# Moving a kernel's small relays to the load queue, with row scores further ahead in the order

## The chip, the cores and the metric

The kernel runs on one core of one Trainium2 chip. The core has five engines with their own instruction streams: the matrix engine (PE, with PEld for its weight loads), VectorE (DVE), ScalarE (ACT), GpSimd (POOL) and SyncE (SP, which here only issues DMAs). They meet through semaphores. The metric is the device time of one execution in microseconds (us); lower is better. The kernel before takes 1952.12 us, the median of 3 runs (1952.05 to 1960.86).

## The reference

One graph-transformer layer on 16 batches of 512 nodes with 384 features, 8 heads of 48, and a feed-forward part of 1536:

```
q, k, v = split_heads(x @ wq + bq), ...(x @ wk + bk), ...(x @ wv + bv)
scores = einsum('bhqd,bhkd->bhqk', q, k) * 48**-0.5 + adj[:, None]
attn = softmax(scores, axis=-1)
x1 = rmsnorm(x + (attn @ v) @ wo + bo, alpha1, gamma1)
ff = silu(x1 @ w1 + b1) @ w2 + b2
out = layernorm(x + rmsnorm(x1 + ff, alpha2, gamma2))
```

All of it is float32. The kernel splits every operand into a high and a low part and adds three products of parts (or two, where that is enough).

## The kernel before, in words

There are two phases. The first does attention for all 16 batches and writes the contexts to DRAM; the second does the output projection, both norms and the feed-forward part.

In the first phase a batch has 8 heads (h) and 4 tiles (t) of 128 rows. For each head:

- `row_scores(b, h, t)`: one matmul into one of two banks `ps_r` (L1527). `row_maximum` on VectorE adds `adj` and reduces to the negated row maximum in `neg_max` (L1184).
- `relay_maximum(b, h)`: when all four maxima of the head are there, a DMA of 2 KB turns them into row 96 of `q_rows` (L861). Before, ScalarE issues it.
- `column_scores(b, h, t)`: two matmuls into bank `ps_c[t]` (L1539, L1541) give the transposed scores, from which row 96 has already taken the maximum. The first waits for the relay (`max_relayed`). `add_adj` on VectorE adds `adjT` (L1201).
- `exponent` (L843) and `probs_high` (L850) on ScalarE, `probs_low` on GpSimd (L686).
- `attend(b, h, t)`: two matmuls with the values (L1561), into a bank that `stage_context` (L190) empties for a store to `ctx_dram`.

Beside that each batch has six projections (`q0` to `q2`, `k0` to `k2`, nine matmuls each, L1498) and four value tiles (nine matmuls of 384 columns each). A projection's result is split by ScalarE (L818) and VectorE (L1167), stored to `qk_dram` (`store_projection`, L478) and loaded back with one head per stripe (`load_rows`, L490) in three groups: heads 0 and 1 from `q0`, `k0`; heads 2 to 4 from `q1`, `k1`; heads 5 to 7 from `q2`, `k2`. The projections `q0` to `q2`, `k0` and `k1` are made a batch ahead, as are the row scores of heads 0 and 1. The same tiles serve every batch, so a load waits until the old contents have been read.

Every engine's order is written out by hand, as a list of calls per batch: batch 0, a loop body (`batch`), and the last batch. Engines run strictly in that order. A call that waits stops everything behind it on its engine, and that holds for SyncE's list of stores and loads too (L540 to L575 are its loop body). The change replaces these lists.

In the second phase, its first batch splits the contexts of batch 1 after steps `CTX_AT` of the feed-forward loop (`context_high` L232, `context_low` L237) and projects them out (L285) from step 9 on.

Of the kernel before, what the change touches and what calls it, by code (L numbers as in the profile page):

```python
# [17 lines left out]
FP32 = mybir.dt.float32  # L18
FP32R = mybir.dt.float32r
ALU = mybir.AluOpType  # L20
# [5 lines left out]
DH = D // H  # L26
# [19 lines left out]
VECTOR_LOWS = [(3, 3), (4, 3), (5, 2), (6, 2), (6, 3), (7, 1), (7, 2), (7, 3)]  # L46
# [22 lines left out]
               "q0", "pv2", "k0", "pv3", "q1", "k1", "pv4", "pv5", "pv6", "q2"]  # L69
# [53 lines left out]
class Shared:  # L123
# [87 lines left out]
    def add_context(self, pool, b):  # L211
        pool.wait_ge(self.ctx_loaded, DMA * (b + CTX_LOADS))
        for k in range(KT):
            pool.tensor_tensor(self.ctx_raw[:, k, :], self.ctx_raw[:, k, :], self.ctx_raw[:, KT + 1 + k, :], ALU.add)\
                .then_inc(self.ctx_added, 1)

    def scale_context(self, pool, b):
        pool.wait_ge(self.sum_inverted, TT * (b + 1))
        for k in range(KT):
            pool.wait_ge(self.ctx_added, KT * b + k + 1)  # L220
            pool.tensor_tensor(self.ctx_raw[:, k, :], self.ctx_raw[:, k, :], self.inv_sum[:, :], ALU.mult)\
                .then_inc(self.ctx_divided, 1)

    def divide_context(self, pool, b):
        self.add_context(pool, b)
        self.scale_context(pool, b)
# [83 lines left out]
def attention_phase(nc, shared, x, xT, adj, adjT, wq, bqT, wk, bkT, wv, bvT, wo, bo, w1, b1T, alpha1, gamma1,  # L310
                    ctx_dram, qk_dram):
    ctx = ExitStack()
    with ctx:  # L313
# [133 lines left out]
        def _(sp):  # L447
# [44 lines left out]

            def load_w1(i):
# [33 lines left out]
            def batch(b):  # L527
# [11 lines left out]

                shared.store_context(sp, ctx_dram, b - 1, 6)  # L540
                context_piece(0)
                store_projection(b, "q", 2)
                load_xT(b + 1)
# [4 lines left out]
                load_rows(b, "k", 2)  # L548
                shared.store_context(sp, ctx_dram, b, 0)
                context_piece(2)  # L550
                shared.store_context(sp, ctx_dram, b, 1)
                context_piece(3)
                store_projection(b + 1, "q", 0)
# [23 lines left out]
            def last_batch():  # L577
# [5 lines left out]
                load_rows(LAST, "q", 2)  # L583
                shared.store_context(sp, ctx_dram, LAST - 1, 7)
                load_rows(LAST, "k", 2)
                load_w1(0)
# [3 lines left out]
                shared.store_context(sp, ctx_dram, LAST, 1)  # L590
                shared.store_context(sp, ctx_dram, LAST, 2)
                load_w1(1)
                load_w1(3)
                shared.store_context(sp, ctx_dram, LAST, 3)
                shared.store_context(sp, ctx_dram, LAST, 4)
                shared.store_context(sp, ctx_dram, LAST, 5)
                load_w1(5)
                load_second_context()
# [10 lines left out]
            load_weights(0, "k", wk, FIRST_COLS, w_first_loaded["k"])  # L609
            load_xT_piece(1)  # L610
            load_xT_piece(2)
            sp.dma_start(bk_c[:, :], bkT).then_inc(consts_loaded, DMA)
# [3 lines left out]
            load_adj(0, 0)  # L616
            load_weights(0, "k", wk, REST_COLS, w_loaded["k"])
            load_adj(0, 1)
            load_weights(1, "q", wq, REST_COLS, w_loaded["q"])
            load_adjT(0, 0)  # L620
            load_adj(0, 2)
            load_adj(0, 3)
# [3 lines left out]
            store_projection(0, "k", 0)  # L626
            stack_first("q", 1)
            store_projection(0, "q", 0)
            stack_first("k", 1)
            store_projection(0, "k", 1)  # L630
            load_adjT(0, 1)
            load_adjT(0, 2)
            store_projection(0, "q", 1)
            load_rows(0, "k", 1)
            load_rows(0, "q", 1)
            load_adjT(0, 3)
            load_xT(1)
            store_projection(0, "q", 2)
            store_projection(0, "k", 2)
            load_rows(0, "q", 2)  # L640
            load_rows(0, "k", 2)
            load_wo()
# [3 lines left out]
            shared.store_context(sp, ctx_dram, 0, 1)  # L646
            store_projection(1, "k", 0)
            load_adj(1, 0)
            shared.store_context(sp, ctx_dram, 0, 2)
            load_adj(1, 1)  # L650
            load_adj(1, 2)
            load_rows(1, "q", 0)
            load_rows(1, "k", 0)
            store_projection(1, "q", 1)
            store_projection(1, "k", 1)
            load_adj(1, 3)
            shared.store_context(sp, ctx_dram, 0, 3)
            load_rows(1, "q", 1)
# [3 lines left out]
            shared.store_context(sp, ctx_dram, 0, 5)  # L662
            load_adjT(1, 1)
            load_adjT(1, 2)
            load_adjT(1, 3)
# [8 lines left out]
        def _(pool):  # L674
# [43 lines left out]
            def batch(b):  # L718
# [3 lines left out]
                probs_low(b, 1, 0, 1)  # L722
                xT_low(b + 1, 0)
                probs_low(b, 1, 2)
# [3 lines left out]
                probs_low(b, 2, 0, 1, 2, 3)  # L728
                probs_low(b, 3, 0, 1, 2, 3)
                probs_low(b, 4, 0, 1, 2, 3)  # L730
                if last_but_one:
                    shared.scale_context(pool, 0)
                probs_low(b, 5, 0, 1, 2, 3)
                if last_but_two:
                    shared.add_context(pool, 0)
                probs_low(b, 6, 0, 1, 2, 3)
                probs_low(b, 7, 0, 1, 2, 3)

            def last_batch():
# [1638 lines left out]
```

## Time and profile before

| | |
|---|---|
| median of 3 runs | 1952.12 us |
| the profiled execution | 1956.29 us, span 1954.5 us |
| PE busy | 1877.4 us, 96% |
| DVE, ACT, POOL busy | 69%, 58%, 67% |
| DMA | 264.91 MB, 136 GB/s over the span |
| mean granted clock | 0.979 |

Busy time is the time in which an engine works on at least one instruction; for PE it is not time at peak. The granted clock is a share of 2.4 GHz, and in one moment it is 1.0 or 0.5. Times of rows are from the span's start. Batch b of the loop is taken from the first row score of its head 2 to that of the next batch: batch 1 starts at 97.3 us, batch 4 at 280.3, batch 15 at 959.6; the second phase starts at about 1030.

### The profile page before, as it was taken

What the parts mean: (1) busy time and instruction counts of PE and PEld (TensorE: products, weight loads), DVE (VectorE), ACT (ScalarE), POOL (GpSimd) and SP (SyncE); (2) the same over time, 40 slices, a digit from 0 to 9 for tenths busy, and PEclk for the clock granted to TensorE, in tenths of its full rate; (3) what the DMA queues carried; (4) which work ended last, traced back from release to release, by engine and by line L of the source; (5) the groups of instructions that cost most, each with busy time, mean ns of one, the idle gap of its engine ahead of it and who ended that gap; (6) DMA issues with size and microseconds to landing.
All of it is one profiled execution on the core that took longest, in us unless ns stands there. A gap on an engine that the chain in (4) does not pass through costs nothing. (4 is left out here: it accounts for less than half of the span.)

```text
span 1954.5 us, 35472 instructions
## 1 busy us (share of the span) xinstructions
PE 1877.4 (96%) x8800; PEld 1629.0 (83%) x8800; DVE 1356.4 (69%) x2599; ACT 1136.7 (58%) x2107; POOL 1319.0 (67%) x1289
## 2 busy tenths in 40 slices
PE   7899999999999999999988999999999999999998
PEld 5687777877778777887767999999999999999997
DVE  6787777777778777778796666556566655656644
ACT  3687777777778667877776443344444334444432
POOL 3777768777687667777776667676666677666743
PEclk8999999999999999999989999999999999999999
DMA  8756776667766686677825221122222112222011
GB/s 236 200 178 179 221 216 178 179 183 212 223 178 179 166 217 196 173 208 206 227 75 175 87 84 51 42 82 86 86 86 71 49 55 82 86 86 86 19 39 41
DMA packets 167513, 264.91 MB, mean 136 GB/s; under 512 B 31024, under 2 KB 60208, under 8 KB 167472
## 3 DMA queue, kind: packets, MB, share of 16 engines
q1 hardware_dynamic: 149040, 264.17, 45.3%
q10 hardware_dynamic: 18432, 0.27, 0.6%
q8 instruction: 16, 0.26, 0.1%
q14 instruction: 25, 0.20, 0.0%
HBM read 170.86 MB, written 92.27 MB: 135 GB/s over the span
## 5 line engine op out<-in xcount | busy, mean ns | idle before, releaser
L686 POOL TENSOR_TENSOR p_lo<-probs,p_hi 128x512 fp32r<-128x512 f32 x504 | 641.3, 1299 | 275.8 <-ACT p_hi L850 231.5
L1184 DVE CUSTOM_DVE_ANT_0 row_logits<-ps_r,adj_s 128x512 f32<-128x512 f32 x512 | 351.6, 687 | 149.3 <-PE ps_r L1527 110.0
L843 ACT ACTIVATE probs<-probs 128x512 f32<-128x512 f32 x512 | 312.2, 624 | 103.8 <-DVE probs L1201 99.8
L1201 DVE TENSOR_TENSOR probs<-ps_c,adjT_s 128x512 f32<-128x512 f32 x512 | 337.6, 684 | 47.1 <-issue 33.9
L850 ACT ACTIVATE p_hi<-probs 128x512 fp32r<-128x512 f32 x512 | 307.5, 622 | 61.7 <-DVE neg_max L1184 47.6
L2209 DVE TENSOR_TENSOR h_lo<-hidden,h_hi 128x512 fp32r<-128x512 f32 x192 | 171.2, 892 | 169.2 <-ACT h_hi L2113 169.1
L2320 PE MATMUL ps_y<-w_hi,h_hi 128*128 128x384 f32 x768 | 257.9, 336 | 0.0
L2320 PE MATMUL ps_y<-w_hi,h_lo 128*128 128x384 f32 x768 | 256.8, 334 | 0.0
L2320 PE MATMUL ps_y<-w_lo,h_hi 128*128 128x384 f32 x768 | 256.8, 334 | 0.0
L1539 PE MATMUL ps_c<-q_rows,k_rows 97*128 97x512 f32 x512 | 215.5, 421 | 38.6 <-DMA q_rows<-neg_max 37.7
L2274 PE MATMUL ps_h<-in_hi,weights_hi 128*128 128x512 f32 x576 | 225.7, 392 | 1.5 <-PEq L313 1.5
L1527 PE MATMUL ps_r<-k_rows,q_rows 96*128 96x512 f32 x512 | 213.8, 431 | 13.8 <-DMA q_rows<-qk_dram 4.2
L2274 PE MATMUL ps_h<-in_hi,weights_lo 128*128 128x512 f32 x576 | 225.2, 391 | 0.0
L2274 PE MATMUL ps_h<-in_lo,weights_hi 128*128 128x512 f32 x576 | 224.3, 389 | 0.0
L2105 ACT ACTIVATE hidden<-ps_h,b_c 128x512 f32<-128x512 f32 x192 | 131.8, 687 | 140.9 <-PE ps_h L2274 140.1
L1541 PE MATMUL ps_c<-q_rows,k_rows 96*128 96x512 f32 x512 | 212.4, 415 | 0.0
L1561 PE MATMUL ps_g<-p_hi,v_s 128*112 128x512 f32 x512 | 206.5, 403 | 2.5 <-DVE p_lo L1210 2.2
L1561 PE MATMUL ps_g<-p_lo,v_s 128*112 128x512 f32 x512 | 205.3, 401 | 0.0
L2091 ACT ACTIVATE squares<-y 128x384 bf16<-128x384 f32 x64 | 33.6, 524 | 289.3 <-DVE y L2156 289.3
L1527 PEld LDWEIGHTS ps_r<-k_rows,q_rows 96*128 96x128 f32 x512 | 156.2, 311 | 50.3 <-DVE neg_max L1184 13.6
L1539 PEld LDWEIGHTS ps_c<-q_rows,k_rows 97*128 97x128 f32 x512 | 102.2, 200 | 64.0 <-DMA q_rows<-neg_max 38.4
L2320 PEld LDWEIGHTS ps_y<-w_hi,h_hi 128*128 128x128 f32 x768 | 144.2, 188 | 0.0
(124 smaller groups left out, 3814.7 us busy)
## 6 DMA issues: line engine op xcount, KB each, us to landing
ctx_dram<-ctx_stage SPq DMA_DIRECT2D x128, 224.0 KB, 3.3
k_rows<-qk_dram SPq DMA_DIRECT2D x96, 288.0 KB, 5.9
ctx_raw<-ctx_dram SPq DMA_DIRECT2D x15, 1792.0 KB, 7.8
qk_dram<-weights_hi SPq DMA_DIRECT2D x47, 512.0 KB, 3.7
qk_dram<-weights_lo SPq DMA_DIRECT2D x47, 512.0 KB, 3.3
q_rows<-qk_dram SPq DMA_DIRECT2D x64, 288.0 KB, 5.3
adj_s<-in_adj SPq DMA_DIRECT2D x64, 256.0 KB, 4.6
adjT_s<-in_adjT SPq DMA_DIRECT2D x64, 256.0 KB, 5.8
```

The costliest lines, as they stand in the source:

```text
L686: pool.tensor_tensor(p_lo[:, h % 2, kt, :], probs[:, h % 2, kt, :], p_hi[:, h % 2, kt, :].bitcast(FP32), ALU.subtract).then_inc(p_lo_done, 1)
L843: nc.scalar.activation(probs[:, h % 2, kt, :], probs[:, h % 2, kt, :], ACT.Exp).then_inc(exp_done, 1)
L850: nc.scalar.activation(p_hi[:, h % 2, kt, :], probs[:, h % 2, kt, :], ACT.Copy).then_inc(p_hi_done, 1)
L1184: nc.vector.tensor_tensor_reduce(out=row_logits[:, :], in0=ps_r[qt % 2][:, :], in1=adj_s[:, qt, :], scale=-1.0, scalar=BIG, op0=ALU.add, o ...
L1201: nc.vector.tensor_tensor(probs[:, h % 2, kt, :], ps_c[kt][:, :], adjT_s[:, kt, :], ALU.add).then_inc(logits_ready, 1)
L1527: nc.tensor.matmul(ps_r[qt % 2][:, :], lhsT=q_rows[0:PAIR, h, qt:N:TT], rhs=k1_rows[0:PAIR, h, :], start=True, stop=True).then_inc(rows_re ...
L1539: nc.tensor.matmul(ps_c[kt][:, :], lhsT=k1_rows[0:MAX_ROW + 1, h, toks], rhs=q_rows[0:MAX_ROW + 1, h, :], start=True, stop=False)
L1541: nc.tensor.matmul(ps_c[kt][:, :], lhsT=k2_rows[0:PAIR, h, toks], rhs=q_rows[0:PAIR, h, :], start=False, stop=True).then_inc(columns_ready, 1)
L1561: last = nc.tensor.matmul(out, lhsT=v_s[:, kt, h, :], rhs=p[:, h % 2, kt, :], start=(kt == 0 and part == 0), stop=(kt == TT - 1 and part = ...
L2209: nc.vector.tensor_tensor(h_lo[:, j, :], hidden[:, j % BUFS, :], h_hi[:, j, :].bitcast(FP32), ALU.subtract).then_inc(h_lo_done, 1)
L2274: last = nc.tensor.matmul(out_ps, lhsT=lhsT, rhs=rhs, start=(n == 0), stop=(n == 3 * len(pairs) - 1))
L2320: end = nc.tensor.matmul(ps_y[t % 2][:, 0:D], lhsT=lhsT, rhs=rhs, start=(n == 0), stop=(n == 3 * JT - 1))
```

## The change

1. `relay_maximum` moves from ScalarE's to SyncE's order; its 128 DMAs stand among SyncE's stores and loads. The wait and the DMA are otherwise the same.
2. The written orders of all five engines in the first phase are other ones. The matrix engine has the same matmuls; row scores stand earlier against the column scores, and the projection `k1` stands behind the last row score of head 7.
3. Loads stand elsewhere in SyncE's order: `load_xT` first in a batch, the `adj` loads earlier, `adjT` and stores of contexts mixed, in the prologue all of `xT` ahead of the first weights.
4. GpSimd's `add_context` and `scale_context` (batches 13 and 14) are cut in three pieces each and spread; of the last batch's low parts another set is VectorE's.
5. In the first batch of the second phase the contexts of batch 1 are split at steps 5, 6, 7, not 6, 7, 8.

```diff
-VECTOR_LOWS = [(3, 3), (4, 3), (5, 2), (6, 2), (6, 3), (7, 1), (7, 2), (7, 3)]
+VECTOR_LOWS = [(5, 2), (6, 0), (6, 2), (7, 0), (7, 1), (7, 2), (7, 3)]
...
+            def relay_maximum(b, h):
+
+                wait_apart(sp, max_done, score_no(b, h, TT - 1), consts_loaded)
+                sp.dma_start(q_rows[MAX_ROW:MAX_ROW + 1, h, :].bitcast(FP32), neg_max[:, h % 4, :])\
+                    .then_inc(max_relayed[h % 2], DMA)
...
-            def relay_maximum(b, h):
-
-                wait_apart(act, max_done, score_no(b, h, TT - 1), consts_ready)
-                act.dma_start(q_rows[MAX_ROW:MAX_ROW + 1, h, :].bitcast(FP32), neg_max[:, h % 4, :])\
-                    .then_inc(max_relayed[h % 2], DMA)
...
                 store_projection(b + 1, "k", 0)
+                relay_maximum(b, 6)
+                load_adj(b + 1, 0)
                 load_rows(b + 1, "q", 0)
-                load_adj(b + 1, 0)
                 load_adj(b + 1, 1)
+                load_adj(b + 1, 2)
                 load_rows(b + 1, "k", 0)
                 store_projection(b + 1, "q", 1)
-                load_adj(b + 1, 2)
+                relay_maximum(b, 7)
                 store_projection(b + 1, "k", 1)
                 load_adj(b + 1, 3)
                 shared.store_context(sp, ctx_dram, b, 3)
                 load_rows(b + 1, "q", 1)
                 load_rows(b + 1, "k", 1)
+                relay_maximum(b + 1, 0)
                 load_adjT(b + 1, 0)
+                shared.store_context(sp, ctx_dram, b, 4)
                 load_adjT(b + 1, 1)
                 load_adjT(b + 1, 2)
-                shared.store_context(sp, ctx_dram, b, 4)
+                relay_maximum(b + 1, 1)
                 load_adjT(b + 1, 3)
...
-        CTX_AT = {6: 0, 7: 1, 8: 2}
+        CTX_AT = {5: 0, 6: 1, 7: 2}
```

The matrix engine's order in the loop body, before, from the last row score of head 7 (the write of `ps_r1`, with its register step ahead). `ps_c` are column scores, here of head 6, `p_hi`, `p_lo` the attend of head 4:

```order
L109 REGISTER_ALU
L1527 MATMUL ps_r1<-k1_rows,q_rows 128x512
L1561 MATMUL ps_g0<-p_hi,v_s 112x512
L1561 MATMUL ps_g0<-p_lo,v_s 112x512
L1539 MATMUL ps_c1<-q_rows,k1_rows 128x512
L1541 MATMUL ps_c1<-q_rows,k2_rows 128x512
L1561 MATMUL ps_g0<-p_hi,v_s 112x512
L1561 MATMUL ps_g0<-p_lo,v_s 112x512
L1539 MATMUL ps_c2<-q_rows,k1_rows 128x512
L1541 MATMUL ps_c2<-q_rows,k2_rows 128x512
```

And in the changed kernel from the same row score (its line is L1525 there):

```order
L109 REGISTER_ALU
L1525 MATMUL ps_r1<-k1_rows,q_rows 128x512
L1483 REGISTER_ALU
L1496 MATMUL ps_g1<-in_hi,weights_hi 128x512
L1496 MATMUL ps_g1<-in_lo,weights_hi 128x512
L1496 MATMUL ps_g1<-in_hi,weights_lo 128x512
L1496 MATMUL ps_g1<-in_hi,weights_hi 128x512
L1496 MATMUL ps_g1<-in_lo,weights_hi 128x512
L1496 MATMUL ps_g1<-in_hi,weights_lo 128x512
L1496 MATMUL ps_g1<-in_hi,weights_hi 128x512
L1496 MATMUL ps_g1<-in_lo,weights_hi 128x512
L1496 MATMUL ps_g1<-in_hi,weights_lo 128x512
```

The projection `k1` and the first column scores of head 6 moved behind the last row score of head 7. Before, 20 matmuls stand between that row score and the first column score of head 7; now 34.

SyncE's order toward the end of batch 14 before (written out, the same as in the loop), from the load of `q_rows` of heads 0 and 1 for the next batch:

```order
L490 DMA q_rows<-qk_dram 48x2x512 [waits q_stored0,column_scores_ready]
L490 DMA q_rows<-qk_dram 48x2x512
L455 DMA adj_s<-in_adj 128x512 [waits row_maximum_done] x2
L490 DMA k1_rows<-qk_dram 48x2x512 [waits k_stored0,column_scores_ready]
L490 DMA k1_rows<-qk_dram 48x2x512
L490 DMA k2_rows<-qk_dram 48x2x512
L478 DMA qk_dram<-weights_lo 128x2x512 [waits proj_hi,proj_lo]
L455 DMA adj_s<-in_adj 128x512 [waits row_maximum_done]
L478 DMA qk_dram<-weights_hi 128x2x512 [waits proj_hi,proj_lo]
```

And in the changed kernel, from the relay of head 6 on:

```order
L498 DMA q_rows<-neg_max 1x128x4 [waits row_maximum_done]
L457 DMA adj_s<-in_adj 128x512 [waits row_maximum_done]
L492 DMA q_rows<-qk_dram 48x2x512 [waits q_stored0,column_scores_ready]
L492 DMA q_rows<-qk_dram 48x2x512
L457 DMA adj_s<-in_adj 128x512 [waits row_maximum_done] x2
L492 DMA k1_rows<-qk_dram 48x2x512 [waits k_stored0,column_scores_ready]
L492 DMA k1_rows<-qk_dram 48x2x512
L492 DMA k2_rows<-qk_dram 48x2x512
L480 DMA qk_dram<-weights_lo 128x2x512 [waits proj_hi,proj_lo]
L498 DMA q_rows<-neg_max 1x128x4 [waits row_maximum_done]
L480 DMA qk_dram<-weights_hi 128x2x512 [waits proj_hi,proj_lo]
```

The relay of head 7 (the second L498) now stands between the stores of `q1` and `k1`, and three `adj` loads stand ahead of the first of them.

## Rows read from the trace of the kernel before

**Rows 1.** The page: PE busy, its granted clock in 40 slices.

```profile
PE 1877.4 (96%) x8800; PEld 1629.0 (83%) x8800; DVE 1356.4 (69%) x2599; ACT 1136.7 (58%) x2107; POOL 1319.0 (67%) x1289
PEclk8999999999999999999989999999999999999999
```

**Rows 2.** Waits of PE, 97.3 to 959.6 us: total, times, longest.

```profile
PE ps_c L1539 <- DMA q_rows<-neg_max: 30.9, 24, 2.4
PE ps_r L1527 <- DMA k_rows<-qk_dram: 4.2, 3, 2.2
```

**Rows 3.** Windows: length; busy us of PE, PEld, DVE, ACT, POOL; clock, DMA share, GB/s.

```profile
280.30:339.80 59.50, 57.67 (x252) 47.47 (x250) 46.92 (x109) 45.63 (x84) 43.56 (x35) 1.00 0.66 189
...
959.60:1061.30 101.70, 86.86 (x358) 70.97 (x357) 85.90 (x137) 71.17 (x125) 71.96 (x54) 0.90 0.48 145
1061.30:1954.50 893.20, 885.96 (x4650) 819.36 (x4648) 545.68 (x838) 364.53 (x700) 562.31 (x692) 1.00 0.20 68
97.30:959.60 862.30, 826.39 (x3502) 678.21 (x3501) 660.85 (x1490) 650.11 (x1194) 629.16 (x498) 0.97 0.69 196
```

**Rows 4.** Timeline, end of batch 3: start, us, engine, line, what.

```profile
263.09 0.40 PE L1498 MATMUL ps_g<-in_hi,weights_lo 128*128 128x512 f32 x1
...
264.48 0.39 PE L1527 MATMUL ps_r<-k_rows,q_rows 96*128 96x512 f32 x1
...
265.74 0.08 DVE L1184 DVE_READ_ACCUMULATOR2_ANT neg_max<- 128x1 f32 x1
...
265.91 0.48 ACTq L861 DMA_DIRECT2D q_rows<-neg_max  x1
...
271.19 0.50 PE L1539 MATMUL ps_c<-q_rows,k_rows 97*128 97x512 f32 x1 [1.63 <-DMA q_rows<-neg_max]
```

**Rows 5.** Landing: relays at 265.9, at 275, all; context store at 266.9.

```profile
DMA to landing us min/median/max: 5.2/5.2/5.2
...
DMA to landing us min/median/max: 5.8/5.8/5.8
...
DMA to landing us min/median/max: 1.9/4.0/7.8
...
DMA to landing us min/median/max: 5.6/5.6/5.6
```

**Rows 6.** Windows of batch 3: its end in two halves.

```profile
262.50:271.50 9.00, 7.37 (x32) 5.78 (x31) 6.22 (x14) 7.30 (x14) 5.62 (x6) 1.00 0.98 304
271.50:280.50 9.00, 9.00 (x33) 7.12 (x32) 5.99 (x14) 5.96 (x11) 6.68 (x6) 0.81 1.05 246
```

**Rows 7.** ScalarE's line before which it waits for maxima, 97.3 to 959.6 us.

```profile
L850 ACT ACTIVATE p_hi<-probs 128x512 fp32r<-128x512 f32 x450 | 270.3, 622 | 49.9 <-DVE neg_max L1184 38.9 <-ACT probs L843 7.3 <-issue 0.3
```

**Rows 8.** SyncE and PE around k1's chain; landings of the three k_rows loads.

```profile
265.57 0.41 SPq L478 DMA_DIRECT2D qk_dram<-weights_hi  x1
...
271.02 1.30 SPq L490 DMA_DIRECT2D k_rows<-qk_dram  x3
...
280.53 0.53 PE L1527 MATMUL ps_r<-k_rows,q_rows 96*128 96x512 f32 x1
...
DMA to landing us min/median/max: 4.7/5.7/7.7
```

**Rows 9.** Last batch and start of the second phase: waits of PE, VectorE's timeline.

```profile
PE ps_x L285 <- DVE ctx_lo L237: 4.0, 1, 4.0
PE ps_c L1539 <- DMA q_rows<-neg_max: 3.1, 1, 3.1
...
1055.05 1.48 DVE L237 SCALAR_TENSOR_TENSOR ctx_lo<-ctx_raw,bv_c,ctx_hi 128x512 fp32r<-128x512 f32 x1
```

**Rows 10.** Waits of PE, 0 to 97.3 us.

```profile
PE ps_g L1498 <- DVE weights_lo L1238: 7.9, 2, 6.5
```

**Rows 11.** Waits of SyncE's queue, 97.3 to 959.6 us.

```profile
SPq L465 <- DVE weights_hi L1167: 69.9, 24, 4.2
```

More of the change, by code:

```diff
@@ L552, in batch @@
                 context_piece(3)
+                relay_maximum(b, 5)
                 store_projection(b + 1, "q", 0)
@@ L1290, in batch @@
-                row_maximum(b, 6, 2)
-                add_adj(b, 4, 1)
+                row_maximum(b, 3, 1)
+                add_adj(b, 1, 0)
+                row_maximum(b, 3, 2, 3)
+                add_adj(b, 1, 1)
                 if last_but_one:
                     shared.invert_sums(dve, 0, 2)
+                v_lo(b, 0)
+                add_adj(b, 1, 2)
+                v_lo(b, 1)
+                row_maximum(b, 4, 0)
+                v_lo(b, 2)
+                add_adj(b, 1, 3)
+                if last_but_one:
+                    shared.invert_sums(dve, 0, 3)
@@ new lines, in batch @@
+                row_maximum(b, 4, 1)
+                add_adj(b, 2, 0, 1)
+                v_lo(b, 3)
+                row_maximum(b, 4, 2)
+                add_adj(b, 2, 2, 3)
+                row_maximum(b, 4, 3)
+                row_maximum(b, 5, 0)
+                add_adj(b, 3, 0)
+                row_maximum(b, 5, 1)
+                add_adj(b, 3, 1)
+                row_maximum(b, 5, 2, 3)
+                row_maximum(b, 6, 0)
+                add_adj(b, 3, 2)
+                row_maximum(b, 6, 1)
@@ L1313, in batch @@
-                row_maximum(b + 1, 0, 3)
-                add_adj(b, 7, 2, 3)
-                row_maximum(b + 1, 1, 0, 1, 2, 3)
+                add_adj(b, 5, 3)
+                add_adj(b, 6, 0, 1, 2)
+                row_maximum(b + 1, 0, 0)
+                add_adj(b, 6, 3)
+                row_maximum(b + 1, 0, 1, 2, 3)
+                row_maximum(b + 1, 1, 0)
+                add_adj(b, 7, 0, 1, 2)
+                row_maximum(b + 1, 1, 1, 2, 3)
+                add_adj(b, 7, 3)
             def last_batch():
@@ L1416, in _ @@
+            row_maximum(0, 1, 0, 1, 2, 3)
+            add_adj(0, 0, 0)
+            row_maximum(0, 2, 0)
             prologue_lo("q2")
-            row_maximum(0, 1, 3)
-            add_adj(0, 0, 0)
-            row_maximum(0, 2, 0, 1)
+            row_maximum(0, 2, 1)
             add_adj(0, 0, 1)
             row_maximum(0, 2, 2)
+            v_lo(0, 3)
+            row_maximum(0, 2, 3)
+            row_maximum(0, 3, 0)
+            low(0, "k2")
             add_adj(0, 0, 2, 3)
-            row_maximum(0, 2, 3)
@@ L1608, in batch @@
-                row_scores(b, 3, 0)
+                column_scores(b, 0, 3)
+                attend(b - 1, 7, 1)
+                row_scores(b, 3, 0, 1)
+                attend(b - 1, 7, 2)
+                column_scores(b, 1, 0)
+                attend(b - 1, 7, 3)
+                row_scores(b, 3, 2)
+                column_scores(b, 1, 1)
                 value(b, 0)
-                column_scores(b, 0, 3)
-                column_scores(b, 1, 0, 1)
-                row_scores(b, 3, 1)
+                row_scores(b, 3, 3)
```

846 lines of the change are left out of this document (394 added, 452 removed).

## The prediction, as it stood before the change was run

> **What bounds the kernel now.** I read the busy shares first: the matrix engine is busy 96% of the span, and the one other thing that stands out is its granted clock, a little under full [rows 1]. Matmul busy time is not peak here, so I asked next what stops the matrix engine. The waits of the fourteen middle batches (97.3 to 959.6 us) have almost one cause: 30.9 us in 24 waits on the DMA that brings a head's row maxima into row 96 of `q_rows`, and 4.2 us in 3 waits on the `k_rows` load [rows 2]. The windows by batch then show the size of it. The fourteen batches take 862.3 us, 61.6 us each, at a mean clock of 0.97; batch 4, at clock 1.00 and 1.8 us idle, takes 59.5 us; the whole second phase (from 1061.3 us) runs at 1.00 with a busy matrix engine and nothing of it is reordered [rows 3]. So the time to be won is in the first phase, and there it is wait plus lower clock.
>
> A batch without either: 250 matmuls, of which 214 have 512 columns and start every 0.232 us (264.48 us back to 263.09 us is six starts), and 36 have 384 columns, which I take at 0.174 us, three quarters of that. 214 x 0.232 + 36 x 0.174 = 55.9 us. Batch 4 gives the same from above: 59.5 less 1.8 idle and about 1 us of drained pipeline around its waits is 56.7. I take 56.3 us. The other engines have room in that: per batch vector 46.9, scalar 46.4, GpSimd 44.1 us busy [rows 3].
>
> The timeline of one batch end shows the mechanism [rows 4]. The last row-score matmul of head 7 starts at 264.48, its maximum is out at 265.74+0.08, the relay is issued at once by ScalarE (265.91) and lands 5.2 us later [rows 5]; the column scores of head 7 start at 271.19, after 1.63 us of idling. Between the two stand 20 matmuls, 21 starts x 0.232 = 4.9 us, and maximum, issue and landing need 6.7. It is the DMA that is slow there: an unloaded relay lands in 1.9 us, in this stretch the DMA share is 0.98 to 1.05 [rows 5, 6].
>
> **The change part by part.**
>
> *Row scores further ahead.* I counted matmuls in the new loop body. Head 7: 34 between its last row score and its first column score (20 before), so 35 x 0.232 = 8.1 us instead of 4.9. Head 0 of the next batch: 29 (24), 7.0 us instead of 5.8. Head 3 and head 5 also gain; head 1 falls from 9.3 to 7.6 and head 2 from 13.4 to 9.4 us, both still over their need of about 1.2 us for score and maximum plus a landing of at most 5 us there. Head 7 needs 6.7 us by the row above, so its wait goes unless the relay starts over 1.4 us later. It goes: 24 waits and 30.9 us in the loop, nearly all heads 7 and 0. A wait also costs about 0.16 us of pipeline restart each, 4 us more.
>
> *Relays on SyncE.* Each issue takes 0.48 us; 8 a batch leave ScalarE (3.8 us) and with them ScalarE's standing before a maximum, 38.9 us in the loop [rows 7]. ScalarE is at 46.4 of 61.6 us, so nothing of that is on the path: 0. What it costs on SyncE is its place. In the new row order the relay of head 7 stands behind the store of projection q1, whose second half VectorE makes right after that maximum (0.75 us), plus 0.42 us issue: 1.2 us late. 8.1 - 6.7 - 1.2 leaves 0.2 us. Ahead of it stand now the three `adj` loads earlier and only one 512 KB store, where before two stores and an `adj` load (1.3 MB in 2.8 us) had just gone out; I take 1 us shorter landing, so it holds. The relay of head 6 waits for the store of k0 in the same way, with 10 us of lead; that of head 3 for the loads of `k_rows` of heads 5 to 7, about 2 us, with 11 us of lead: both hidden. The relay of head 0 stands right behind the `k_rows` load of heads 2 to 4 and now ahead of all four `adjT` loads (two stood ahead of it); it landed in 5.8 us [rows 5]. 7.0 us against 1.2 + 5.8 is a draw.
>
> *Loads spread.* The cover that the old waits gave to another transfer goes. The first row score of head 2 in a new batch needs `k_rows` of heads 2 to 4. Its chain: last matmul of projection k1 263.09, store issued 265.57, landed 5.2 later, three loads from 271.02 on over 1.3 us, the last landing 7.7 us after its issue, near 280; the row score starts at 280.53 [rows 8]. That is 16.8 us. The matmuls in between are 59 before and 61 after, 14.2 us without waits. With the old transfers that is a wait of 2.6 us per batch, in place of the one removed; one batch start shows it already, with 2.2 us [rows 2]. What shortens the chain is that an `adj` load (256 KB) moves from its middle to before it, and that the first `adjT` load falls behind the relay: 0.52 MB at the 246 to 304 GB/s of the full stretches is 2 us. Bounds: 0 to 2.6 us per batch; I take 1.0 with what is left for head 0.
>
> *The clock.* 862.3 x 0.03 = 26 us were lost to half-speed stretches in the loop; they lie behind the waits (271.5 to 280.5 us has 0.81), and the second phase, without waits, has none [rows 3, 6]. If the waits shrink to 1 us, most go. Bounds 0 and 1.8 us per batch (the present mean); I take 0.5, nearer to the rows without waits.
>
> Sum for the loop: 14 x (56.3 + 1.0 + 0.5) = 809, against 862.3: **-53 us**. Bounds: 14 x 56.3 = 788 (-74) and 14 x (56.3 + 2.6 + 1.8) = 850 (-12).
>
> *Ends.* In the last batch head 7 has 12 matmuls between and 3.1 us of wait; 13 x 0.232 = 3.0 us; now 18 of 512 columns and 9 of 384 stand there, 6.0 us, against 3.0 + 3.1 needed: -3. In the first batch of the second phase the contexts of batch 1 are split one step earlier: `ctx_lo` ended at 1056.5 and the output projection waited 4.0 us for it [rows 9]; now its third part follows the 1.76 us weight split, about 1053.7: -2.9. Two of the three half-speed stretches of this part (clock 0.90 of 101.7 us, 10 us lost) follow those two waits; I count half of their 6.8 us, -3.4. In the prologue `xT` goes ahead of the first weights, the first store ahead of the stacking copies, and q weights behind one more load; its largest waits are 7.9 us for weights, 6.5 of them the start [rows 10]. I see its relays gaining (`wo` loads earlier) and the weights and rows losing a little: -1, between -5 and +5.
>
> Total -53 - 9 - 1 = -63 on a span of 1954.5, plus the 1.8 us that the profiled execution has outside its span: 1893 us. The profiled execution (1956.3) is 4 us over the median of the runs shown, 1952.1; the half-speed stretches vary between executions, so I leave that in the range.
>
> **A rule that speaks against the second part.** The rows show no advantage for the relay on ScalarE's own queue: issued at 265.91 it landed in 5.2 us, the context store that SyncE issued 1 us later in 5.6 [rows 5]. The Trainium skill, page "DMA: Bandwidth & Descriptors", section "Queues, rings and completion order", says that each DMA engine takes turns between the queues that have work, a packet at a time, and consumes one ring in order. By that rule a relay of 2 KB that joins the loads' ring loses its turns. What would follow from it here is the second rival.
>
> **Rivals.**
> 1. *The rows take over.* The k1 store to `k_rows` chain stays 16.8 us: 2.6 us of wait per batch and the clock falls as now. 14 x (56.3 + 2.6 + 1.8) = 850, less 7 at the ends: 1937; with half of the clock cost, 1925. For it: three of the fourteen batches show that wait already [rows 2]. Against: 0.5 MB leaves the chain. 20%.
> 2. *The relay lands later in the loads' queue.* It then lands like the loads beside it, up to 7.7 us in the full stretch [rows 8]. Heads 7 and 0 need 1.2 + 7.5 us and have 8.1 and 7.0, less SyncE's 1.2: waits of 1.8 and 1.7, with the old clock cost: 14 x (56.3 + 3.5 + 1.8) = 862, as before. 1946 to 1956. Against it the equal landings above. 6%.
> 3. *SyncE blocks, slower than before.* The relay of head 7 waits in a line behind the `k_rows` load of heads 0 and 1, which waits for its store to land, and the store of q1. If these are ready over 4 us after the maximum (I count 1.2), the wait is over 4 us per batch and everything behind it on SyncE slips too: 14 x (56.3 + 5 + 2.5) = 893, +31, about 1985. It decides from a lateness of about 3 us on. For it: SyncE already stands 69.9 us in the loop for VectorE's half of the k projections alone [rows 11]. Against: nothing between the two in the new order waits for later work than that maximum. 9%.
> 4. *The order doesn't fit VectorE* and new small waits for maxima and logits take back half: 1920. 5%.
>
> **How the numbers follow.** My case has 60%, 1893 us, with 1872 to 1915 as its own range. With rivals 1 and 4 the range becomes 1870 to 1935. A measurement tells 0.5% (10 us) from no change. Faster: 60 + 20 + 5 = 85%; rival 2 is mostly no change, 5%; slower 10%.
>
> **What would show it.** The wait for q_rows<-neg_max below 8 us in the loop, a batch of 57 to 58.5 us, the clock in the loop at 0.99; left over, a wait at the first row score of head 2 for k_rows. A landing of the relay over 6 us where it was 5.2 shows rival 2; a relay issued over 3 us after its maximum shows rival 3. A prologue longer than 102 us would be a miss of that term.

## The result: 1939 us, a quarter of the forecast gain

The changed kernel takes 1939.2 us (median of 8 runs, 1930.9 to 1947.1); the kernel before, run beside it, takes 1956.0 us (8 runs). The ratio is 0.9917, with a 95% interval of 0.9895 to 0.9939: faster by 16 us (16.8 between the two medians), where 63 were forecast. 1939 lies outside the forecast range of 1870 to 1935.

First the page of the changed kernel: busy share of PE, and the granted clock in 40 slices.

```profile
PE 1873.3 (97%) x8800; PEld 1620.1 (84%) x8800; DVE 1355.3 (70%) x2598; ACT 1130.3 (58%) x2107; POOL 1320.1 (68%) x1290
PEclk8999999999999999999999999999999999999999
```

PE is again the busy engine. Beside [rows 1] only one slice is brighter. Next its windows (length; busy us of PE, PEld, DVE, ACT, POOL; clock, DMA share, GB/s): the fourteen middle batches, one of them, the last batch, the second phase.

```profile
100.00:950.90 850.90, 826.49 (x3502) 672.35 (x3500) 661.00 (x1491) 642.79 (x1190) 630.01 (x497) 0.98 0.72 197
465.90:525.80 59.90, 58.31 (x250) 47.42 (x250) 46.91 (x106) 45.56 (x85) 43.99 (x35) 1.00 0.72 196
950.90:1052.00 101.10, 89.18 (x382) 73.03 (x383) 85.78 (x138) 76.30 (x134) 72.89 (x57) 0.95 0.54 163
1052.00:1939.90 887.90, 880.65 (x4625) 814.62 (x4623) 544.53 (x836) 360.84 (x695) 562.11 (x692) 1.00 0.20 67
```

The span fell from 1954.5 to 1939.9 us, by 14.6. The start takes 100.0 us instead of 97.3 (+2.7), the fourteen batches 850.9 instead of 862.3 (-11.4), the rest 989.0 instead of 994.9 (-5.9). The second row says most: a batch at clock 1.00 takes 59.9 us, where [rows 3] had 59.5 for one at the same clock. Over the batches without a half-speed stretch the means are 60.3 us before (4 batches) and 60.0 after (8). What the loop gained is nearly all clock: the clock record has 47.8 us at half speed in the old loop and 27.3 in the new, which cost 23.9 and 13.6 us. These are of one profiled execution each.

The waits of PE in the loop (us in total, times, longest) tell why:

```profile
PE ps_r L1525 <- DMA k_rows<-qk_dram: 18.5, 15, 2.4
PE ps_c L1537 <- DMA q_rows<-neg_max: 3.2, 10, 0.7
PE ps_g L1496 <- DVE v_s L1167: 1.1, 1, 1.1
PE ps_r L1525 <- DVE neg_max L1178: 0.8, 2, 0.5
```

The wait for relays fell from 30.9 us to 3.2, as forecast. The wait for `k_rows` rose from 4.2 to 18.5 [rows 2]. One batch boundary shows it; the timeline of PE and of SyncE's queue (start, us, engine, line, what), then the landings of the k1 store and of the three `k_rows` loads:

```profile
449.57 0.40 PE L1496 MATMUL ps_g<-in_hi,weights_lo 128*128 128x512 f32 x1
...
452.09 0.41 SPq L480 DMA_DIRECT2D qk_dram<-weights_hi  x1
452.75 0.37 SPq L457 DMA_DIRECT2D adj_s<-in_adj  x1
453.36 0.57 SPq L195 DMA_DIRECT2D ctx_dram<-ctx_stage  x1
455.99 0.87 SPq L492 DMA_DIRECT2D q_rows<-qk_dram  x2
457.17 1.29 SPq L492 DMA_DIRECT2D k_rows<-qk_dram  x3
...
466.12 0.62 PE L1525 MATMUL ps_r<-k_rows,q_rows 96*128 96x512 f32 x1 [1.40 <-DMA k_rows<-qk_dram]
```

```profile
DMA to landing us min/median/max: 4.7/4.7/4.7
...
DMA to landing us min/median/max: 5.9/6.8/7.8
```

k1's last matmul starts at 449.57, its store goes out 2.5 us later, the loads at 457.17, the last of them lands at 465.8 and the row score starts at 466.12: 16.6 us. Over the fourteen batches the chain from k1 to the last landing takes 16.7 us, where the old trace has 16.6. It did not get shorter, and the matmuls from there to the row score take 14.2. Nor did fewer bytes pass: between the issue of the k1 store and the last landing the DMA engines moved 3.75 MB before and 3.72 MB after (means over 13 batch ends, from the packets of the two traces).

At the start (0 to 100 us) PE waits 10.1 us for the first weights, where [rows 10] has 6.5, and longer for its first relay:

```profile
PE ps_g L1496 <- DVE weights_lo L1232: 10.1, 1, 10.1
PE ps_c L1537 <- DMA q_rows<-neg_max: 8.6, 2, 8.1
```

and in the last batch and the start of the second phase the context costs 1.2 us instead of 4.0, the last relay 0.6 instead of 3.1 [rows 9]; a row score of head 7 waits 3.6 us for VectorE's maximum, where the old order had one of head 5 waiting 2.9:

```profile
PE ps_r L1525 <- DVE neg_max L1178: 3.9, 2, 3.6
...
PE ps_x L287 <- DVE ctx_lo L239: 1.2, 1, 1.2
...
PE ps_c L1537 <- DMA q_rows<-neg_max: 0.6, 1, 0.6
```

### The profile page after: what moved, and what is told of

It is laid out like the page before. It is cut to its first block and busy times, and to the rows that moved or that the text cites. A ratio compares the mean times of both kernels' runs of the same rounds, so it can differ in the third digit from the quotient of the medians.

```text
span 1939.9 us, 35471 instructions
## 1 busy us (share of the span) xinstructions
PE 1873.3 (97%) x8800; PEld 1620.1 (84%) x8800; DVE 1355.3 (70%) x2598; ACT 1130.3 (58%) x2107; POOL 1320.1 (68%) x1290
## 5 line engine op out<-in xcount | busy, mean ns | idle before, releaser
L888 ACT ACTIVATE p_hi<-probs 128x512 fp32r<-128x512 f32 x512 | 303.5, 620 | 5.1 <-PE ps_g L1559 0.9
L1525 PE MATMUL ps_r<-k_rows,q_rows 96*128 96x512 f32 x512 | 211.7, 439 | 27.5 <-DMA k_rows<-qk_dram 18.5
L1537 PE MATMUL ps_c<-q_rows,k_rows 97*128 97x512 f32 x512 | 207.7, 406 | 13.1 <-DMA q_rows<-neg_max 12.5
L1525 PEld LDWEIGHTS ps_r<-k_rows,q_rows 96*128 96x128 f32 x512 | 154.6, 310 | 68.4 <-DVE neg_max L1178 29.1
L1539 PE MATMUL ps_c<-q_rows,k_rows 96*128 96x512 f32 x512 | 206.5, 403 | 0.0
L2306 PEld LDWEIGHTS ps_y<-w_lo,h_hi 128*128 128x128 f32 x768 | 144.2, 188 | 0.0
```

Of the source, the lines that this page charges most:

```text
L888: nc.scalar.activation(p_hi[:, h % 2, kt, :], probs[:, h % 2, kt, :], ACT.Copy).then_inc(p_hi_done, 1)
L1525: nc.tensor.matmul(ps_r[qt % 2][:, :], lhsT=q_rows[0:PAIR, h, qt:N:TT], rhs=k1_rows[0:PAIR, h, :], start=True, stop=True).then_inc(rows_re ...
L1537: nc.tensor.matmul(ps_c[kt][:, :], lhsT=k1_rows[0:MAX_ROW + 1, h, toks], rhs=q_rows[0:MAX_ROW + 1, h, :], start=True, stop=False)
L1539: nc.tensor.matmul(ps_c[kt][:, :], lhsT=k2_rows[0:PAIR, h, toks], rhs=q_rows[0:PAIR, h, :], start=False, stop=True).then_inc(columns_ready, 1)
L2306: end = nc.tensor.matmul(ps_y[t % 2][:, 0:D], lhsT=lhsT, rhs=rhs, start=(n == 0), stop=(n == 3 * JT - 1))
```

## The experiments

**Two theories of the loop.** Theory A is rival 1 of the prediction in a sharper form: a chain that is carried from batch to batch (row score of head 2, 43.2 us to the last matmul of k1, 16.7 us of store and load, row score of head 2) makes 60 us whatever is done about relays. Of the 43.2 us, 41.7 are matmuls back to back (55.9 - 14.2). Theory B: the new order has many small waits for VectorE, and the load lies beside them. The first kernel takes the load away: in the loop's batches each of the three `k_rows` loads of heads 2 to 4 brings one row and leaves the others out, so its result is not the layer's.

```diff
+ if kind == "k" and g == 1 and not isinstance(b, int):
+     src = qk_dram[b, "qk".index(kind), part, heads[0] * DH:heads[0] * DH + 1, :]
+     sp.dma_start(rows_of[name][row:row + 1, heads[0], :].bitcast(FP32), src)\
+         .then_inc(rows_loaded[kind][g], DMA)
+     continue
```

> Leaves out: in the loop batches the three loads of `k_rows` for heads 2 to 4 carry one row each (2 KB) instead of 32 rows of three heads (192 KB). Store, waits and order stay. Theory A (a chain through the k1 projection, its store and this load sets the batch): the wait of the first row score of head 2, 18.5 us in the changed kernel, falls below 3 us, an undisturbed batch goes from 60.0 to 58.4 us, and with half of the remaining clock loss the time is 1905 to 1918. Theory B (many small waits on VectorE and the row maxima set it, the load only lies beside them): the wait goes all the same, but half or more of it comes back as other waits; 1926 to 1937.

(By the trace the three loads carry 48 rows of three heads, 288 KB each, not 192.)

Measured: 1912.3 us, ratio 0.9785 (0.9756 to 0.9813), within theory A's range. The window of its loop, and its waits there:

```profile
98.10:918.50 820.40, 813.67 (x3501) 665.42 (x3501) 658.42 (x1489) 642.54 (x1192) 630.50 (x497) 1.00 0.68 192
```

```profile
PE ps_c L1542 <- DMA q_rows<-neg_max: 3.4, 9, 0.9
PE ps_r L1530 <- DMA k_rows<-qk_dram: 1.7, 2, 1.2
```

58.6 us per batch instead of 60.8, clock 1.00: the load and the half-speed stretches behind its wait were 30 of the 42 us that the loop misses. The other 12 are theory B's: in the batches at full clock, gaps of 2.4 us over the 55.9 us of back-to-back matmuls are left, most of them without any wait of PE that the trace names. The two theories do not exclude each other: part of these gaps lies in the chain's 43.2 us.

**More time for the chain.** The k2 projection goes ahead of the row score that waits.

```diff
+ projection(b, "k2")
  row_scores(b, 2, 0, 1)
  column_scores(b, 0, 0, 1, 2)
  row_scores(b, 2, 2)
- projection(b, "k2")
  ...
+ low(b - 1, "q2")
  row_maximum(b, 2, 0)
- low(b - 1, "q2")
```

> The same computation in another order: the k2 projection (9 matmuls, 2.1 us) stands at the head of the loop batch, ahead of the first row score of head 2, so that the load has 2.1 us more. Theory A: the wait for k_rows falls from 18.5 to under 3 us and the chain over one batch gets 2.1 us shorter; 1912 to 1924. Theory B: the k2 projection then waits for VectorE (the q2 projection's second half), the column scores of head 0 come later and the waits for maxima and logits grow; 1930 to 1942.

Measured: 1944.4 us, 0.9942 (0.9921 to 0.9963): on theory B's side, 2 us above its range. The k_rows wait is gone, and another of the same size stands in its place:

```profile
PE ps_g L1496 <- DVE weights_lo L1161: 18.3, 13, 1.5
PE ps_r L1525 <- DVE neg_max L1178: 3.9, 15, 0.5
```

The k2 projection needs the bank that VectorE empties with its half of q2, and VectorE works without a break up to it. The next kernel takes that wait away too, by an earlier half of q2 on VectorE and ScalarE; of its edit this is VectorE's part.

```diff
- row_maximum(b + 1, 1, 1, 2, 3)
+ row_maximum(b + 1, 1, 1, 2)
+ low(b, "q2")
+ row_maximum(b + 1, 1, 3)
```

> The k2 projection at the head of the batch, as in the run before, whose new wait (19.6 us in 14 times for VectorE's half of the q2 projection) is taken away: VectorE makes that half before the last row maximum of head 1 and ScalarE its half one step earlier. Theory A: both waits are gone, an undisturbed batch is 58.3 to 58.8 us, 1910 to 1922. Theory B: VectorE, filled without a break from 520 to 525.5 us there, passes the delay on to the next maxima and logits, and the time stays at 1930 to 1944.

Measured: 1927.9 us, 0.9861 (0.9833 to 0.9888), between the two. Neither wait is left and the clock is 1.00, but a batch takes 59.5 us (2.1 us added to the loop, which holds one k2 projection less here): the waits for maxima grew to 4.8 us in 17 times, from 0.8 in 2. Both theories hold in part here; pushing one thing forward on VectorE pushes another back.

**A shorter chain with the same bytes.** Of the three heads in the waiting load only head 2 is needed at once.

```diff
- GROUPS = ((0, 1), (2, 3, 4), (5, 6, 7))
+ GROUPS = ((0, 1), (2,), (3, 4), (5, 6, 7))
  ...
  load_rows(b + 1, "q", 1)
  load_rows(b + 1, "k", 1)
  relay_maximum(b + 1, 0)
+ load_rows(b + 1, "q", 2)
+ load_rows(b + 1, "k", 2)
```

> Same computation, same bytes: the loads of `q_rows` and `k_rows` for heads 2 to 4 are split in two groups; head 2 goes first (480 KB instead of 1440 KB), then the relay of head 0, then heads 3 and 4. Theory A (the chain k1 projection, store, k_rows load sets the batch): from the end of k1 to the last k_rows landing that the first row score of head 2 needs it takes 13 to 14.5 us instead of 16.7, the wait falls from 18.5 to below 5 us, the half-speed time falls with it, 1910 to 1922. Theory B: the batch gains less than half of that, 1926 to 1936. If ten issues instead of five make SyncE late for what stands behind (relays 0 and 1, adjT), waits for neg_max and probs grow and it is 1940 or more.

Measured: 1918.4 us, 0.9814 (0.9784 to 0.9844), theory A's range. SyncE's timeline and the landing of head 2's `k_rows` loads:

```profile
262.61 0.43 SPq L481 DMA_DIRECT2D qk_dram<-weights_hi  x1
...
268.21 1.28 SPq L493 DMA_DIRECT2D k_rows<-qk_dram  x3
270.96 0.47 SPq L499 DMA_DIRECT2D q_rows<-neg_max  x1
...
272.89 1.29 SPq L493 DMA_DIRECT2D k_rows<-qk_dram  x3
```

```profile
DMA to landing us min/median/max: 2.1/2.1/2.1
```

k1's last matmul started at 260.09, so the chain is about 11 us instead of 16.7, shorter than the 13 to 14.5 expected: a third of the bytes lands in 2.1 us instead of 5.9 to 7.8. The k_rows wait in the loop is 0.8 us, the clock 1.00, a batch 59.2 us. So the chain is what set most of the loop's length, shown by taking its bytes away and by reordering them.

**Did it bound the kernel before, too?** The same split in the old kernel, nothing else changed:

> The kernel before with the loads of heads 2 to 4 split so that head 2 goes first; everything else as before. By the chain picture both limits stand side by side before the change, and the relays' comes first: the k_rows wait (4.2 us, 3 times) goes, the relay wait (28.6 us) stays, 1944 to 1955. If the load split alone made the gain of e6 (1918): under 1935.

Measured: 1939.1 us, 0.9911 (0.9885 to 0.9938), between the two expectations and as much as the whole change under study brought. Window and waits of its loop:

```profile
93.60:940.40 846.80, 815.36 (x3501) 669.36 (x3500) 660.05 (x1489) 648.85 (x1193) 628.23 (x497) 0.99 0.67 198
```

```profile
PE ps_c L1546 <- DMA q_rows<-neg_max: 24.2, 21, 1.8
PE ps_g L1505 <- ACT ctx_stage L191: 6.5, 8, 1.3
```

The k_rows wait of 4.2 us is gone, the relay wait falls only from 30.9 to 24.2 (head 0's relay lands in 4.8 us, median, where it took 5.8), and 6.5 us of waits for `ctx_stage` are new; the gain of 15.5 us in the loop is the clock (47.8 us at half speed become 17.1). The forecast's picture, in which the wait for relays is cured by their place and their lead alone, was too simple already for the old kernel: the row loads had a part in its waits. How much of the gain is the chain and how much the earlier landing of that relay, this run does not separate.

**The relays' queue.** The prediction costed the move to SyncE at nothing. Three kernels test it first: the new orders with relays on ScalarE, once placed by program position (e3) and once by ScalarE's idle times in the trace (e8), and the old orders with relays on SyncE (e4).

The place of head 0's relay in e8; in e3 it stands behind `probs_high(b, 7, 0, 1)`:

```diff
  stage_context(b, 5)
+ relay_maximum(b + 1, 0)
  exponent(b, 7, 0, 1)
  probs_high(b, 7, 0, 1)
```

> The changed kernel with all relays of row maxima back on ScalarE, each at the place in ScalarE's new order where its maximum is ready; all other orders stay. If the queue is neutral, as the prediction costed it (0): 1934 to 1944; head 7's relay is then issued about 0.1 us after its maximum instead of 1.7, which gives back the 5 us of relay waits in the loop at most, and the first batch gains up to 5 us because relay (0, 0) no longer stands behind the first k_rows loads. If standing before a maximum costs ScalarE what it feeds (rival): 1945 to 1960, with the wait of the column scores or attends for ScalarE's or GpSimd's work grown.

> All relays on ScalarE again, but those of heads 0, 1, 2, 3 and 7 one or two steps earlier in its order than in e3, at the places where ScalarE is idle or just before their maximum is ready in the trace of the changed kernel. If it was only the place (relay of head 0 issued 3.0 us after its maximum in e3, 25.8 us of gaps): this lateness falls below 0.6 us and the time is 1934 to 1946. If the move to ScalarE itself costs, by ScalarE standing before maxima or by a slower landing on its queue: still 1955 or more.

> The kernel before with its relays on SyncE, each at the place among its loads and stores that corresponds to its time of issue; all other orders stay. Queue neutral: 1950 to 1960 (ratio to before 0.997 to 1.003), the relay wait stays near 31 us in the loop. If the move to SyncE alone brought the measured gain: 1935 to 1945. If SyncE blocks on the maxima or the relays land later among the loads: 1965 to 1985 and a longer landing than 5.3 us.

Measured: e3 1977.0 us, 1.0115 (1.0089 to 1.0142), slower than both kernels and 17 us above the higher of its two ranges; e8 1937.4, 0.9910 (0.9878 to 0.9941), the time of the changed kernel; e4 1968.5, 1.0055 (1.0034 to 1.0077), slower than before. Waits in the loop, of e3:

```profile
PE ps_r L1526 <- DMA k_rows<-qk_dram: 18.3, 14, 2.4
PE ps_c L1538 <- DMA q_rows<-neg_max: 16.4, 14, 1.9
```

of e8:

```profile
PE ps_r L1526 <- DMA k_rows<-qk_dram: 19.9, 13, 2.3
...
PE ps_c L1538 <- DMA q_rows<-neg_max: 0.4, 1, 0.4
```

and of e4:

```profile
PE ps_c L1539 <- DMA q_rows<-neg_max: 34.2, 27, 2.3
PE ps_r L1527 <- DMA k_rows<-qk_dram: 13.3, 11, 2.2
```

In e3 head 0's relay leaves 3.0 us (median) after its maximum, behind exponentials, in e8 0.1: place, not queue. With a relay wait and a k_rows wait close together e3 also loses most to the clock (0.96 in the loop). In e4 the relays are issued at once (0.1 to 0.2 us) but those of heads 0 and 3, behind row loads, land in 6.7 and 6.5 us where the old trace has 5.8 and 4.3 (medians): the prediction's rival 2, there. It is the smaller part of the 12 us that e4 is slower: the relay wait grew by 3.3 us (30.9 to 34.2), the k_rows wait by 9.1 (4.2 to 13.3), as the chain from k1 takes 17.4 us there instead of 16.6. In the new orders the queue made no difference that can be told by the time, and little by the landings: head 0's relay lands in 6.2 us on either queue, head 7's in 5.5 on SyncE and 5.2 on ScalarE (medians, changed kernel and e8). What was late there was covered by the chain. The next kernel tests that cover: in the changed kernel head 7's relay goes ahead of the q1 store, behind which it left 1.7 us late.

```diff
+ relay_maximum(b, 7)
  store_projection(b + 1, "q", 1)
- relay_maximum(b, 7)
```

> The changed kernel with this one place alone (head 7's relay ahead of the store of q1); the k_rows chain stays whole. Theory A: the chain covers the relay, the 5 us of relay waits at head 7 turn into wait for k_rows, 1935 to 1942, no difference to the changed kernel. If instead the two waits are separate, 5 to 20 us faster, 1920 to 1934.

Measured: 1941.0 us, 0.9912 (0.9883 to 0.9940), no difference. The waits of its loop:

```profile
PE ps_r L1525 <- DMA k_rows<-qk_dram: 22.5, 14, 3.2
...
PE ps_c L1537 <- DMA q_rows<-neg_max: 1.0, 1, 1.0
```

Relay waits 3.2 to 1.0, k_rows waits 18.5 to 22.5 (17.9 in e5, whose loop is that of the changed kernel): what is saved at one is paid at the other. That is a chain.

**The start.** e5 puts back two places of SyncE's order (the first k weights ahead of the second and third piece of `xT`; relay (0, 0) ahead of the first `k_rows` loads), e9 only one memset of GpSimd (with the wait that its new place needs).

> Only the first batch's SyncE order is changed back in two places: the first k weights ahead of the second and third piece of xT, and relay (0, 0) ahead of the first k_rows loads instead of behind them. If these two places are the 2.7 us that the changed kernel is late at the start of batch 1: the wait for the first weights falls from 10.1 to about 7, the relay wait of 8.1 us to about 4, batch 1 starts at 93 to 97 instead of 100.0 and the time is 1931 to 1936. If the wait only moves on (to the next weights, then to the rows of head 2, which were waited for 4.2 us before): batch 1 still starts at 99 to 100 and the time is 1937 to 1941.

> The changed kernel with GpSimd's memset of the ones row of `k1_rows` (3.51 us) put back behind its split of the k weights, where it stood before. In the changed kernel VectorE's first weight half takes 3.03 us and ends 0.3 us behind this memset, where the next one of the same size takes 0.42; in e5, with the weights loaded first, it still ended at 9.46. If the memset holds VectorE up: that instruction takes 0.4 to 1.0 us, the wait before the first matmul falls from 10.1 to about 7.5 and batch 1 starts 2.5 us earlier, 1934 to 1938. If it is the later load of the weights: the start stays at 10.1 and the time at 1937 to 1941.

```diff
+ split_wk_rest()
+ pool.wait_ge(w_ready["k"], 1)
  pool.memset(k1_rows[MAX_ROW:MAX_ROW + 1, :, :].bitcast(FP32), 1.0).then_inc(ones_set, 1)
  pool.wait_ge(ones_set, 1)
- split_wk_rest()
```

Measured: e5 1936.2 us (ratio 0.9895, 0.9863 to 0.9928), e9 1934.2 (0.9888, 0.9867 to 0.9910); neither can be told from the changed kernel by its time, the traces tell more. GpSimd and VectorE in the changed kernel:

```profile
5.67 3.51 POOL L818 MEMSET k_rows<- 1x4096 f32 x1
...
5.82 0.69 DVE L1237 TENSOR_TENSOR in_lo<-rows,in_hi 128x512 fp32r<-128x512 f32 x1 [0.24 <-ACT in_hi L867]
6.43 3.03 DVE L1230 TENSOR_SCALAR weights_hi<-probs 128x384 fp32r<-128x384 f32 x1
...
9.96 0.42 DVE L1230 TENSOR_SCALAR weights_hi<-probs 128x384 fp32r<-128x384 f32 x1
```

VectorE in e9:

```profile
6.92 0.42 DVE L1231 TENSOR_SCALAR weights_hi<-probs 128x384 fp32r<-128x384 f32 x1
```

and GpSimd and VectorE in the kernel before:

```profile
2.10 3.51 POOL L776 MEMSET k_rows<- 96x4096 f32 x1
...
4.90 0.99 DVE L1236 TENSOR_SCALAR weights_hi<-probs 128x384 fp32r<-128x384 f32 x1
```

The same instruction takes 3.03 us while the memset runs and 0.42 without it; the first matmul comes at 8.0 instead of 10.1 us. The memset had been moved ahead of the weight split, and VectorE's instruction ended 0.28 us behind it (9.46 against 9.18). The kernel before has the same thing in small: its TENSOR_SCALAR started under the memset of 96 partitions and also ended 0.28 us behind it (5.89 against 5.61). The TENSOR_TENSOR at 5.82 took 0.69 us beside the memset, what it takes without one in e9. The Trainium skill, page "SBUF — State Buffer", section "Who interferes with whom", says that VectorE in a mode that uses two ports shares a pair of ports with GpSimd, and that whoever comes second is blocked for the other's whole instruction; the trace agrees, 3.03 us against 0.42, though it does not tell in which mode the instruction ran. In e5 the weights came earlier and the first matmul still began at 10.1. Its relay wait of 8.1 us shrank to 1.5, but the rows of head 2 were waited for 4.1 us instead. Batch 1 starts at 97.2 in e5 and 96.9 in e9, but it does so at 98.1 in e1 and 97.2 in e14 too, whose first batch is that of the changed kernel: 2 to 3 us of its start differ from one execution to the next. So of the 2.7 us only the 2.1 at the first matmul are shown, and that they reach batch 1 is not.

**Both together.** e10 has head 2's rows first and the start as before, on SyncE, VectorE and GpSimd; e11 is e10 with the relays on ScalarE at e8's places; e12 is e10 with e7's order; e13 is e10 with e14's edit.

> Head 2's rows first (as e6) and the start put back in four places: weights ahead of the second piece of xT on SyncE and on VectorE, the memset of the ones row behind the weight split, relay (0, 0) ahead of the first k_rows loads. If both gains add up: first matmul at 6.5 to 7 us, batch 1 starts at 90 to 93 instead of 96.5 in e6, 1911 to 1916. If the start only trades waits (weights, then rows of head 2, then relay): 1917 to 1921 as e6.

> As e10, with all relays on ScalarE at the places of e8. In e8 no relay was waited for in the loop. If the queue only shifts landings: the 4.2 us of relay waits of e6 go, SyncE has ten issues less between its loads, 1906 to 1914. If SyncE's order, without the relay as a brake between the two groups of rows, sends more loads at once and head 2's rows land later: 1914 to 1924.

> As e10, and the k2 projection at the head of the batch with q2's halves early, as e7. Theory A says that the k_rows chain no longer bounds after head 2's rows go first, so that 2.1 us more for it bring nothing: 1911 to 1920, with the same small waits for maxima and logits. If the chain still binds in part, it is 3 to 8 us faster than e10.

> As e10 (head 2's rows first, start put back, relays on SyncE), and in the loop head 7's relay is issued ahead of the store of projection q1 instead of behind it. e10 has 0.45 us of gap per batch at head 7's first column score and its relay 1.73 us after the maximum; e11, on ScalarE, 0.09 us and no gap, and is 21 us faster. If the place on SyncE is what costs: lateness about 0.1, slack over 1 us as in e11, 1896 to 1908. If it is the queue (the relays land among the loads): the slack appears, but the small gaps for maxima and logits and the time stay, 1911 to 1918.

| kernel | relays | us | ratio (95%) | batch, us | head 7 relay late by, us |
|---|---|---|---|---|---|
| changed | SyncE | 1939.2 | 0.9917 (0.9895 to 0.9939) | 60.8 | 1.71 |
| e10 | SyncE | 1917.2 | 0.9794 (0.9768 to 0.9819) | 59.3 | 1.73 |
| e12 | SyncE | 1919.4 | 0.9810 (0.9784 to 0.9837) | 59.6 | 1.73 |
| e13 | SyncE, head 7 earlier | 1907.5 | 0.9753 (0.9729 to 0.9776) | 58.6 | 0.09 |
| e11 | ScalarE | 1896.3 | 0.9694 (0.9668 to 0.9721) | 57.9 | 0.09 |

The last two columns are from the traces (loop length over 14, for e12 with 2.1 us added as for e7; median from maximum to issue). e12 equals e10: with head 2 first, more time for the chain brings nothing. The first matmul of e10 at 6.5 us shows that wait put right, but batch 1 starts at 94.9 where 90 to 93 were expected (96.5 in e6), a gain too small to see in the time. e11 is 10 us below its range; the window and waits of its loop:

```profile
92.30:903.40 811.10, 808.14 (x3502) 666.12 (x3501) 660.78 (x1489) 649.70 (x1191) 630.54 (x496) 1.00 0.73 207
```

```profile
PE ps_c L1546 <- DMA q_rows<-neg_max: 1.3, 1, 1.3
PE ps_g L1505 <- DVE v_s L1176: 1.1, 1, 1.1
PE ps_r L1534 <- DMA k_rows<-qk_dram: 0.3, 1, 0.3
```

e11 beats both kernels, by 3.1% and 2.2%. Without the chain the place of head 7's relay is worth 10 us (e10 to e13; 8 by the ratios), where with it it was worth nothing (changed kernel to e14). The other 11 us between e13 and e11 no run separates, but the traces say where most of them lie. Of the 0.6 us by which the batches differ, 0.5 is in the first 28 matmuls from the row score of head 2 on (7.3 us in e13, 6.8 in e11), and there VectorE waits for `adjT`, in e13

```profile
DVE probs L1203 <- DMA adjT_s<-in_adjT: 10.3, 10, 1.3
```

and in e11

```profile
DVE probs L1204 <- DMA adjT_s<-in_adjT: 1.4, 4, 0.5
```

In e13 SyncE issues the `adjT` loads behind the relay of head 0 and stands there for its maximum; they go out 1.5 us later against the row score of head 2 than in e11, where no relay is in that order. So the cost of SyncE seems to be what it holds up behind a relay, the mechanism of rival 3 in small, and not the landing of the relay. No run moves these loads alone, so this is argued from two traces.

## Why the prediction was wrong, point by point

- *What bounds the kernel.* Read rightly as far as it went: waits and clock of the first phase. That nearly all the loss hung on the relays' place and lead failed; e15 gains 17 us without moving a relay.
- *Relay waits go.* Right: 30.9 to 3.2 us in the loop. The slack of 0.2 us was not there: head 7's relay is late by 1.71 us (forecast 1.2) and lands in 5.5 (5.3 before, medians), not 1 us sooner as taken. That the wait stayed small in spite of this is in part the chain's cover (e14, e10).
- *Loads spread: the k_rows chain.* The step that failed. "0.52 MB leaves the chain, 2 us" did not happen: between the k1 store and the last landing the queues moved 3.75 MB before and 3.72 MB after, and the chain stayed at 16.7 us. The store lands in 5.0 us (mean; 5.3 before), the loads take 8.9 from the first issue to the last landing (8.6), and the 1440 KB of three heads' rows stayed in line. The term was 1.0 us per batch with head 0's rest; the wait at head 2 alone is 1.3, with the drained pipeline behind it 1.5.
- *The floor.* 56.3 us was taken; with the chain gone 2.4 us over 55.9 are left (e1), and e11, the best, has 2.0. Of this the sum had 0.4. The old order has about 1 us of such small gaps per batch, which the reading of batch 4 hid in "drained pipeline". This is rival 4, sized at 5%, and it is there beside rival 1.
- *The clock.* 0.5 us per batch taken, 1.0 measured, from 1.7. It followed the waits as said, but the waits had moved and not gone. In the loops of e10 and e11, where most of them are gone, it is 0.
- *Together.* Forecast per batch 57.8 us, measured 60.8: about 1.5 from the chain, 0.5 from relays, 1.0 from the clock and 1.9 from small gaps stand over the 55.9. Rival 1 (20%) named the mechanism, and its loop of 850 us meets the measured 850.9, but partly by luck: it had 2.6 us of wait and 1.8 of clock per batch, both too much, and 0.4 of small gaps, too little.
- *The queue at nothing.* Right by the time (e8), but by cover. The lateness of 1.7 us costs about 10 us as soon as the chain is short (e13), and in the old orders the move to SyncE costs 12 us (e4). Of an advantage of a queue of its own the traces show 0.3 us at head 7 and none at head 0 (e8).
- *Ends.* -5.9 against -9: relay and context gained 5.3 of the forecast 5.9 us and the clock rose from 0.90 to 0.95; waits for a maximum (3.9 us, 2.9 before) and for `ctx_stage` (1.3, new) took part of it back. e14, with the same orders there, takes 992.7 us where the changed kernel has 989.0, so 3.7 us of this term differ between two executions.
- *Start.* +2.7 against -1, within its bounds (-5 to +5) but for reasons that were not listed: GpSimd's moved memset, part of the changed orders and nowhere in the prediction, held VectorE for 2.6 us and the first matmul for 2.1. The relays were called a gain, and relay (0, 0), behind the first `k_rows` loads, is waited for 8.1 us; without that wait the rows of head 2 are waited for instead (e5). How much of the 2.7 is the change and how much the execution stays open.

## What to carry to other kernels

When a wait that recurs in each round of a loop is removed, measure every other chain that crosses the same boundary from its first producer to its consumer, add the matmuls of the rest of the round, and compare the sum with the round: if it is within a few per cent, the gain ends there. Moving loads about shortened nothing here as long as the same bytes passed between the producer and the landing; splitting off the part that is needed first did. A cost that measures zero under a longer wait comes back when that wait goes, so cost it without its cover. And when a small DMA moves to another engine's order, look at what stands behind it there.

## What was not expected of the hardware

- The granted clock did not follow the sum of the waits. The loop of the changed kernel has 18.5 us of waits for `k_rows` in 15 times, up to 2.4 us, and 27.3 us at half speed; that of e2 has 18.3 us of waits for VectorE in 13 times, none over 1.5 us, and its clock is 1.00. The length of one wait does not separate them alone: five of the six half-speed stretches of the changed kernel came behind waits of 1.3 to 1.7 us. What does is open.
- Loads of 96 KB (one head) landed 2.1 us after their issue where those of 288 KB in the same place needed 5.9 to 7.8, and the 2 KB relay behind them 1.9 instead of 6.2 (medians). Behind loads of 288 KB but on ScalarE's queue that relay took 6.2 as well (e8), so it was not the queue that made it land late.
- A memset of one partition held a VectorE instruction on 128 partitions for 2.6 us, and left another beside it alone.
